# Rotated queries and keys transposed in fp32, and split into fp16 halves after the transpose

## The diff under test

The addition on GpSimd writes `roped` wider: the keys of each head twice, then the queries once, so that six blocks of 64 columns lie side by side. TensorE transposes four pieces of it in fp32, which fill the bank. ScalarE copies the high parts from the bank into `stack` in fp16, the queries' part with 64 partitions. VectorE subtracts these from the bank, and writes the keys' low part to `aug` and the queries' low part to partitions 64 to 127 of `stack`, before it releases the bank. The remaining copy of a high part, from `stack` to `aug`, is made by DMA in two transfers per unit, for which TensorE waits at the start of the unit. The fp16 tile `halves` and its three writers are gone.

```diff
-        halves = sb("halves", [P, 2, HALVES], F16)
+        roped = sb("roped", [P, 2, 6, D], F32)
...
+            def queries(n, b, half):
+
+                sp.wait_ge(tp_free, before_pack(n, 4 * half + 3) + 1)
+                sp.dma_start(aug[0:64, b, 0:2, 512 * half:512 * half + 512],
+                             stack[0:64, b, 2:4, 512 * half:512 * half + 512]).then_inc(query_copied, 16)
+
             def max_row(n, b):
 
+                queries(n, b, 0)
+                queries(n, b, 1)
...
                 if not (isinstance(g, int) and g < 2):
-                    pool.wait_ge(lo_ready, g - 1)
-                nc.gpsimd.tensor_tensor(roped[:, t % 2], rope_a[:, t % 2], rope_b[:, t % 2],
+                    pool.wait_ge(pack_tp, g - 1)
+                nc.gpsimd.tensor_tensor(roped[:, t % 2, 2:6].rearrange("p (h c) d -> p h c d", h=2),
+                                        rope_a[:, t % 2, 2:4].unsqueeze(2).to_broadcast([P, 2, 2, D]),
+                                        rope_b[:, t % 2, 2:4].unsqueeze(2).to_broadcast([P, 2, 2, D]), ALU.add)
+                nc.gpsimd.tensor_tensor(roped[:, t % 2, 0:2], rope_a[:, t % 2, 0:2], rope_b[:, t % 2, 0:2],
                                         ALU.add).then_inc(roped_ready, 1)
...
-            def keys_twice(n, t):
...
-            def stacks(n, b, t):
+            def highs(n, b, t):
 
                 act.wait_ge(pack_tp, BT * n + t + 1)
-                nc.scalar.activation(stack[:, b, :, t * P:(t + 1) * P],
-                                     tp16[:, 0:512].rearrange("p (a t) -> p a t", a=4), ACT.Copy)
-                nc.scalar.activation(aug[0:64, b, :, t * P:(t + 1) * P],
-                                     tp16[0:64, 256:768].rearrange("p (a t) -> p a t", a=4),
-                                     ACT.Copy).then_inc(tp_free, 1)
+                tok = slice(t * P, (t + 1) * P)
+                nc.scalar.activation(stack[:, b, 0:2, tok], tp_ps[:, 0:256].rearrange("p (a t) -> p a t", a=2), ACT.Copy)
+                nc.scalar.activation(stack[0:64, b, 2:4, tok], tp_ps[0:64, 256:512].rearrange("p (a t) -> p a t", a=2),
+                                     ACT.Copy).then_inc(high_ready, 1)
...
             def pack(n, t):
 
-                i = t % 2
-                pe.wait_ge(lo_ready, BT * n + t + 1)
-                pe.wait_ge(twice_ready, BT * n + t + 1)
+                pe.wait_ge(roped_ready, BT * n + t + 1)
                 w = before_pack(n, t)
                 if not (isinstance(w, int) and w == 0):
                     pe.wait_ge(tp_free, w)
-                for hh in range(2):
-                    k, q = K_AT[hh], Q_AT[hh]
-                    nc.tensor.transpose(tp16[:, hh * P:(hh + 1) * P], halves[:, i, k:k + 2 * D], ident16[:])
-                    nc.tensor.transpose(tp16[:, (2 + hh) * P:(3 + hh) * P], halves[:, i, q:q + 2 * D], ident16[:])
-                    mm = nc.tensor.transpose(tp16[0:D, (4 + hh) * P:(5 + hh) * P],
-                                             halves[:, i, k + 2 * D:k + 3 * D], ident16[:])
+                for i, a in enumerate((2, 4, 0, 1)):
+                    mm = nc.tensor.transpose(tp_ps[:, i * P:(i + 1) * P],
+                                             roped[:, t % 2, a:a + 2, :].rearrange("p a d -> p (a d)"), ident[:])
                 mm.then_inc(pack_tp, 1)
...
             def unit(n, p, b, prev, nxt):
 
+                pe.wait_ge(query_copied, 32 * (n + 1))
                 pe.wait_ge(mrow_ready, 32 * (n + 1))
...
-            def high(n, t):
...
-            def low(n, t):
...
+            def lows(n, b, t):
+
+                dve.wait_ge(high_ready, BT * n + t + 1)
+                tok = slice(t * P, (t + 1) * P)
+                nc.vector.tensor_tensor(aug[0:64, b, 2:4, tok], tp_ps[0:64, 0:256].rearrange("p (a t) -> p a t", a=2),
+                                        stack[0:64, b, 0:2, tok], ALU.subtract)
+                nc.vector.tensor_tensor(stack[64:128, b, 2:4, tok], tp_ps[0:64, 256:512].rearrange("p (a t) -> p a t", a=2),
+                                        stack[0:64, b, 2:4, tok], ALU.subtract).then_inc(tp_free, 1)
...
             def unit(n, b, prev, nxt):
                 for s in range(SLOTS):
...
                         for i in MAX_AT.get(s, ())[1:]:
                             maximum(n + 1, i)
-                        if split is not None:
-                            low(n + 1, split)
+                        if s in PACK_AT:
+                            lows(n + 1, 1 - b, PACK_AT[s])
```

More of the change, by code:

```diff
@@ L92 @@
     SIDE += [("max", i) for i in MAX_AT.get(_s, ())[1:]]
-Q_AT = [0, 5 * D]
-K_AT = [2 * D, 7 * D]
-HALVES = 10 * D
 TP_USES = BT + 1 + 2
@@ L231, in attention @@
         rope_b = sb("rope_b", [P, 2, 4, D], F32)
-        roped = sb("roped", [P, 2, 4, D], F32)
+        roped = sb("roped", [P, 2, 6, D], F32)
         maskf = rope_a[:, 0].rearrange("p (m a) d -> p m (a d)", m=2)
-        halves = sb("halves", [P, 2, HALVES], F16)
         stack = sb("stack", [P, B, 4, S], F16)
@@ L270, in attention @@
         qkv_ready, rope_terms, roped_ready = sm("qkv_ready"), sm("rope_terms"), sm("roped_ready")
-        hi_ready, lo_ready, twice_ready = sm("hi_ready"), sm("lo_ready"), sm("twice_ready")
+        high_ready, query_copied = sm("high_ready"), sm("query_copied")
         vhi_ready, qkv_free = sm("vhi_ready"), sm("qkv_free")
@@ L409, in value_high @@
                                      ACT.Copy).then_inc(vhi_ready, 1)
-            def keys_twice(n, t):
[L413 to L416, removed]
-            def stacks(n, b, t):
-                act.wait_ge(pack_tp, BT * n + t + 1)
-                nc.scalar.activation(stack[:, b, :, t * P:(t + 1) * P],
-                                     tp16[:, 0:512].rearrange("p (a t) -> p a t", a=4), ACT.Copy)
-                nc.scalar.activation(aug[0:64, b, :, t * P:(t + 1) * P],
-                                     tp16[0:64, 256:768].rearrange("p (a t) -> p a t", a=4),
-                                     ACT.Copy).then_inc(tp_free, 1)
+            def highs(n, b, t):
+                act.wait_ge(pack_tp, BT * n + t + 1)
+                tok = slice(t * P, (t + 1) * P)
+                nc.scalar.activation(stack[:, b, 0:2, tok], tp_ps[:, 0:256].rearrange("p (a t) -> p a t", a=2), ACT.Copy)
+                nc.scalar.activation(stack[0:64, b, 2:4, tok], tp_ps[0:64, 256:512].rearrange("p (a t) -> p a t", a=2),
+                                     ACT.Copy).then_inc(high_ready, 1)
             def exps(n, s):
@@ L452, in unit @@
                         if s in PACK_AT:
-                            stacks(n + 1, 1 - b, PACK_AT[s])
-                        if s - 1 in PROJECT_AT:
-                            keys_twice(n + 1, PROJECT_AT[s - 1])
+                            highs(n + 1, 1 - b, PACK_AT[s])
                         if s == MAX_ROWS_AT:
@@ L462, in _ @@
                     value_high(0, 0, t)
-                if 1 <= t <= BT:
-                    keys_twice(0, t - 1)
                 if t < NP_ - 1:
@@ L467, in _ @@
                 if t >= 2:
-                    stacks(0, 0, t - 2)
+                    highs(0, 0, t - 2)
             act.wait_ge(s_wo, 16)
@@ L682, in rope_products @@
                                         ALU.mult).then_inc(rope_terms, 1)
[L684 to L690, removed]
-            def high(n, t):
[L693 to L697, removed]
-            def low(n, t):
-                dve.wait_ge(hi_ready, BT * n + t + 1)
-                nc.vector.tensor_tensor(places(t, 1), rotated(t), places(t, 0), ALU.subtract).then_inc(lo_ready, 1)
+            def lows(n, b, t):
[5 more added lines that the diff above has]
+                                        stack[0:64, b, 2:4, tok], ALU.subtract).then_inc(tp_free, 1)
             def value_low(n, b, t):
@@ L745, in unit @@
                 for s in range(SLOTS):
-                    now, split, late = (PROJECT_AT.get(s - i) for i in range(3))
+                    now, late = PROJECT_AT.get(s), PROJECT_AT.get(s - 2)
                     if nxt:
@@ L753, in unit @@
                             value_low(n + 1, 1 - b, late)
-                        if split is not None:
-                            high(n + 1, split)
                     if prev and s in CONTEXT_AT:
@@ L781, in _ @@
                     value_low(0, 0, t - 1)
-                    high(0, t - 1)
-                    low(0, t - 1)
+                if 2 <= t <= BT + 1:
+                    lows(0, 0, t - 2)
                 for i in range(NMP):
```

## The program it belongs to

```python
h = jnp.take(W, x, axis=0)
# attention on _layernorm(h)
qkv = jnp.einsum('bsh,hf->bsf', x, wqkv).reshape(b, s, 3, H, D)
q, k, v = (qkv[:, :, 0], qkv[:, :, 1], qkv[:, :, 2])
q = rope_alternate(q, pos)
k = rope_alternate(k, pos)
q = q / jnp.sqrt(jnp.float32(D)).astype(q.dtype)
logits = jnp.einsum('bqhd,bkhd->bhqk', q, k)
causal = jnp.where(jnp.tril(jnp.ones((s, s), dtype=bool))[None, None], 0.0, NEG_INF)
probs = jax.nn.softmax(logits + causal, axis=-1)
ctx = jnp.einsum('bhqk,bkhd->bqhd', probs, v).reshape(b, s, H * D)
return jnp.einsum('bsf,fh->bsh', ctx, wo)
...
h = h + _L0_ffn_ref(_layernorm(h, axis=-1), ...)
```

## Baseline

| what | value |
|---|---|
| measured, median of three runs | 1237.84 us |
| span of the profiled execution | 1236.3 us |
| TensorE matmuls busy over the span | 959.5 us (78%) |
| VectorE busy | 831.7 us (67%) |
| ScalarE busy | 687.2 us (56%) |
| GpSimd busy | 578.5 us (47%) |
| TensorE, VectorE, ScalarE, GpSimd busy in 60 to 470 us | 347.04, 323.46, 276.88, 225.98 us of 410 |
| granted TensorE clock in 60 to 470 us | 0.94 |
| from `halves` split to transposed copies, mean of one: high, low, keys again, into stack, into aug | 845, 677, 309, 601, 583 ns |

### One profiled run, no edit

One profiled execution on the slowest core, in us unless ns is written; L12 is line 12 of the kernel. 1 busy time (PEld: TensorE's weight loads), 2 busy tenths in 40 slices (PEclk: granted clock), 3 DMA queues, 4 the chain that ended last, 5 costly groups with the idle time before them and its releaser, 6 DMA issues. The chain is left out here.

```text
span 1236.3 us, 29387 instructions
## 1 busy us (share of the span) xinstructions
PE 959.5 (78%) x9298; PEld 652.3 (53%) x9299; DVE 831.7 (67%) x1867; ACT 687.2 (56%) x1638; POOL 578.5 (47%) x644
## 2 busy tenths in 40 slices
PE   1669889889888889798898898876003999999990
PEld 1325555555555555455555555556001777777770
DVE  6778789589689688697697697746850444444444
ACT  3647668567577567576576577666541233322320
POOL 6426556456456465465466465665682111111110
PEclk9959999899899899999899899985555999999995
DMA  5123000000000000000000000113581111111106
GB/s 210 63 75 94 2 1 2 2 2 2 2 2 2 2 2 1 2 2 1 3 2 1 3 2 1 59 38 96 170 295 60 39 43 43 38 38 43 43 26 208
DMA packets 30798, 53.08 MB, mean 43 GB/s; under 512 B 3600, under 2 KB 25360, under 8 KB 30192
## 3 DMA queue, kind: packets, MB, share of 16 engines
q1 hardware_dynamic: 24416, 38.14, 9.9%
q0 software_dynamic: 4176, 11.43, 2.6%
q10 hardware_dynamic: 2112, 2.10, 0.5%
HBM read 35.03 MB, written 16.55 MB: 42 GB/s over the span
## 5 line engine op out<-in xcount | busy, mean ns | idle before, releaser
L348 POOL TENSOR_TENSOR probs<-p,probs 128x512 f16<-128x512 f32 (+3 forms) x384 | 348.5, 927 | 80.2 <-ACT probs L433 80.0
L432 ACT ACTIVATE p<-bank 128x512 f32<-128x512 f32 (+3 forms) x384 | 188.2, 490 | 100.4 <-PE bank L554 77.6
L713 DVE TENSOR_REDUCE mx<-bank 128x1 f32<-128x512 f32 (+3 forms) x384 | 202.9, 547 | 25.9 <-PE bank L535 18.6
L356 POOL TENSOR_TENSOR roped<-rope_a,rope_b 128x256 f32<-128x256 f32 x128 | 92.9, 726 | 264.2 <-DVE rope_b L680 264.2
L433 ACT ACTIVATE probs<-bank 128x512 f16<-128x512 f32 (+3 forms) x384 | 189.5, 493 | 0.0
L502 PE MATMUL bank<-w_in,xT 128*128 (+1 forms) x768 | 160.8, 350 | 1.7 <-DVE v L705 1.1
L549 PE MATMUL bank<-stack 128*128 128x512 f16 (+3 forms) x384 | 130.7, 340 | 28.1 <-issue 20.7
L1162 POOL DMA_INDIRECT choice_y<-y_sb,store_index x39 | 37.4, 959 | 230.7 <-DVE y_sb L1238 230.7
L532 PE MATMUL bank<-stack 128*128 128x512 f16 (+3 forms) x384 | 126.9, 339 | 19.3 <-DVE mx L713 17.1
L570 PE MATMUL bank<-v,probs 128*128 128x65 f16 x3456 | 128.5, 195 | 4.5 <-POOL probs L348 4.5
L551 PE MATMUL bank<-aug 65*128 65x512 f16 (+3 forms) x384 | 131.0, 343 | 0.0
(11 more groups left out here) (149 smaller groups left out, 1825.3 us busy)
## 6 DMA issues: line engine op xcount, KB each, us to landing
w_in<-gate SPq DMA_DIRECT2D x8, 704.0 KB, 5.2
w_in<-up SPq DMA_DIRECT2D x8, 704.0 KB, 5.3
w_in<-down SPq DMA_DIRECT2D x8, 640.0 KB, 5.8
slot_x<-zeros SPq DMA_DIRECT2D x1, 5011.5 KB, 22.1
x_in<-slot_x SPq DMA_DIRECT2D x39, 128.5 KB, 2.1
y_choices<-choice_y SPq DMA_DIRECT2D x8, 512.0 KB, 6.8
probs<-wqkv SPq DMA_DIRECT2D x1, 3072.0 KB, 10.9
out<-h ACTq DMA_DIRECT2D x4, 512.0 KB, 5.1
```

The lines of the kernel that those rows point to most:

```text
L348: nc.gpsimd.tensor_tensor(p16[1][:, s // NPC, c:c + w], p32[:, s % RING, 0:w], p16[0][:, s // NPC, c:c + w], ALU.subtract).then_inc(plo_do ...
L356: nc.gpsimd.tensor_tensor(roped[:, t % 2], rope_a[:, t % 2], rope_b[:, t % 2], ALU.add).then_inc(roped_ready, 1)
L432: nc.scalar.activation(p32[:, s % RING, 0:w], st_ps[s % 2][:, 0:w], ACT.Exp)
L713: nc.vector.reduce_max(mx[:, hf, 8 * hh + qt:8 * hh + qt + 1], side_ps[bank][:, 0:w], AX.X).then_inc(side_free, 1)
```

## On the chip

The kernel now needs 6.1% less time.

The changed kernel takes 1162.07 us, the median of four runs (1160.85 to 1163.31), against 1236.33 us for the kernel before on the same chip. The ratio is 0.939, with a 95% interval of 0.9364 to 0.9416.

A forecast was written before the change was run, and what follows sets the result against it. The prediction took TensorE to set the pace in the attention units, busy for 347 of 410 us. From 1238 us it took 43 us of transposes and 5 us of waiting for the split: 1190 us, range 1168 to 1220 us.

The forecast's parts named there:

- The term for TensorE's work: Attention tiles' transposes: 0.77 us falls to 0.43 us, 0.34 us less for each of 128 tiles, 43 us in all.
- VectorE's term: Split per tile: 1.52 us goes, two subtractions of about 0.41 us come; no time for it in the sum.
- the wait for the split: TensorE before the transposes: some 19 us of waiting over the attention, of which 5 us was counted as gain.
- the wait for VectorE's subtraction of the context's low part: TensorE's waits for the context's low part: expected to stay, with no gain counted.
- The rival: Bank held through two copies and two subtractions: TensorE waits 0.7 us longer per tile, adding 90 us, 1285 us; slower 7%.
- GpSimd's added sum: GpSimd, per tile: an addition of some 0.47 us, for which it has room.
- the copies of the queries by DMA: DMA copies for a unit: said to run slots before the unit that needs them; no time counted.

## Review

### Why the prediction was right in direction and too small in size

**What the change did.** Six fp16 transposes of split halves became four fp32 transposes of the unsplit sum, and VectorE now makes the low parts from the PSUM bank. The time fell from 1236 to 1162 us. The forecast was 1190 us, with a range of 1168 to 1220 us.

**The main cause: two nearly full engines were relieved together.** The change lightened TensorE by 0.32 us and VectorE by 0.69 us per tile, net, by the lengths of their operations. Measured on the changed kernel, 0.33 us of TensorE work per tile given back costs 31 us (1193 us); 0.70 us of VectorE work in operations that read PSUM costs 37 us (1199 us); both cost 50 us (1212 us), of a gain of 75 us. Each engine's relief is worth more when the other is relieved too: TensorE's is worth 31 us with VectorE light and 13 us with VectorE loaded (1212 less 1199). The kernel before, with only its six transposes put in an order that takes 0.54 us instead of 0.77, says the same from the other side: 29 us less TensorE work brought 13 us.

**The term for TensorE's work was right as work.** The prediction took 0.77 less 0.43 us per tile from two stretches of the timeline, 43 us in all; the trace after shows 0.32 us, 41 us in all. It was read as if TensorE alone set the pace, so that all of it would reach the time, and that did not hold: this work given back cost 31 us with VectorE light and 13 us with VectorE loaded. So this term stood in the sum for more time than the work was worth alone, and by luck made up for part of the term that was missing.

**The step that failed is VectorE's term.** The prediction called TensorE the pace setter, since it was busy for 347 of 410 us and VectorE for 323, worked out that VectorE would shed 1.52 and gain 0.82 us per tile, and put that relief at nothing; the only term beside TensorE's work was 5 us for the wait for the split. VectorE's load alone measures 37 us. An average hid it. In the kernel before, VectorE was busy for 91 to 100% of each of the last six twelfths of a unit, counted from one transpose of the maxima to the next, and for 20 and 36% of the first two, where it has little to do for the tiles. TensorE was at 85 to 96% in five of those six, and at 64% in the last. An engine that idles at one end of a unit and is full at the other is not slack where it is full.

**What made VectorE that full.** The old split read its input from SBUF while GpSimd was at work there. In the kernel before, the low part took 409 ns clear of GpSimd's operations and 848 ns under them; the cast 282 and 935 ns. It is not a gradual slowing. In the timeline of the kernel before, from 300 us on, a low part starts at 299.90 us under a GpSimd operation that ends at 300.55 us, and ends 0.28 us later; the one at 303.99 us starts clear of GpSimd:

```profile
299.59 0.96 POOL L348 TENSOR_TENSOR probs<-p,probs 128x384 f16<-128x384 f32 x1
...
299.90 0.93 DVE L701 TENSOR_TENSOR halves<-roped,halves 128x256 f16<-128x256 f32 x1
...
303.99 0.41 DVE L701 TENSOR_TENSOR halves<-roped,halves 128x256 f16<-128x256 f32 x1
```

All 83 low parts of that trace that started while a GpSimd operation had over 150 ns left ended 279 to 285 ns after that operation's end, and all 98 such casts 147 to 153 ns after it. So VectorE was held until GpSimd's operation was done, and the hold counts as busy time. By the means of all 128 tiles (846 and 740 ns) the holds made up some 114 us of the length of these operations in the kernel before, an estimate: 128 x (846 - 282 + 740 - 409) ns. The new low parts read the PSUM bank as their fp32 source and took 413 and 418 ns, whatever GpSimd did, although they too read one tile from SBUF. Clear of GpSimd the old pair takes 282 + 409 = 691 ns and the new one 831 ns, so all of VectorE's relief is holds that went, and none of it is less work. No run gave the old split a time or a source clear of GpSimd and left the rest as it was. The Trainium skill, "GPSIMD Engine Reference", section "Specifications", says that GpSimd's SBUF interfaces are shared with VectorE, with contention for VectorE instructions that have two SBUF inputs or run in a 2-port mode; the traces here agree for the subtraction with two SBUF inputs (409 against 848 ns). The cast has one SBUF input and is held as well; whether it ran in such a mode no run shows. With a cast of this kind put back into the changed kernel, unwaited by TensorE, the kernel took 1242 us; with a subtraction, 1261 us, at 0.93 and 1.07 us per operation.

**The wait for the split was not the prize.** The prediction counted 5 us for transposes that no longer stand behind VectorE's split. TensorE's idle time before the transposes fell by 2.47 us per unit (2.51 to 0.04), but 0.91 us came back before the maxima. Only 1.36 us of it was the wait for the split. The other 1.15 us was the wait for VectorE's subtraction of the context's low part, which must release the bank first; the prediction expected that wait to stay. It went, some 17 us in 15 units. VectorE makes that low part in its order soon after the split, in one unit after a cast of 0.90 and a subtraction of 1.02 us, and the wait came back to 0.62 us per unit with the cast put back at the split's place and to 0.24 us with both loads given back elsewhere. With the cast in place it made no difference whether TensorE waited for it (1243 against 1242 us), and a wait for VectorE's turn without the load cost 4 us (1216 against 1212 us), within the spread. In these pairs TensorE lost about the same time whether or not that wait was there.

**The rival did not come about.** The bank is held through two copies and two subtractions, and TensorE waits for the second subtraction 2.6 us in 500, not 0.7 us per tile. GpSimd's added sum (454 ns per tile) shows no wait on TensorE in the list of 200 to 700 us. TensorE's idle time at the start of a unit, where it waits for the copies of the queries by DMA, is 1.55 us where it was 1.66.

**What stays open.** With both loads given back the kernel takes 1212 us and not 1236, so some 25 us are not attributed. The two profiled executions are 33 us apart. On TensorE a unit has 2.24 us more idle time before the transposes in the kernel before, 0.91 us less before the maxima, and 0.67 us more in its other matmuls; what causes the difference is open. The executions differ there in four ways that no run separated. VectorE is busy for 36.82 us per unit against 37.37 in the kernel before, at most 8 us in all. ScalarE is busy for 28.2 against 32.7 us. VectorE idles 1.45 us more per unit in the kernel before, partly for the rotated sum and the maxima. And the granted TensorE clock is at its half level (1.2 GHz) for 32 us of the 15 periods against 56 us in the kernel before, where the matmuls of a unit other than the transposes take 0.67 us more; that is 10 us at most. Whether the clock is a cause or follows from the work was not tried. Nor was the place of VectorE's load: the 0.70 us given back stood away from the split, so that nothing long ran just ahead of the transposes and of the context's low part.

### What to carry to other kernels

Before a saving is priced, look at the busy share of each engine in the stretch where the change acts and not over the stage: two engines at 85 and 79% on average can both be full where it matters, and relieving only the busier one then returned 13 us for 29 us of its work. Where VectorE and GpSimd both work on SBUF, compare the shortest and the mean duration of each VectorE group. Where the spread is wide, see whether the long ones end a fixed time after a GpSimd operation: then most of their length is a hold, and the same work with its fp32 source in PSUM may cost less although it is not less work, as here (0.83 against 1.52 us). An experiment that gives a load back has to use operations whose measured duration is that of the load.

### What the runs showed of the hardware

Mixing widths among transposes was dear. In the kernel before, a start follows a piece of 128 output partitions after 0.05 us when both are that wide, and 0.15 to 0.18 us pass around a piece of 64:

```profile
202.18 0.22 PE L518 MATMUL bank<-ident,halves 128*128 128x128 f16 x1
202.33 0.24 PE L519 MATMUL bank<-ident,halves 128*64 128x128 f16 x1
202.51 0.23 PE L517 MATMUL bank<-ident,halves 128*128 128x128 f16 x1
202.57 0.22 PE L518 MATMUL bank<-ident,halves 128*128 128x128 f16 x1
```

Putting the two narrow pieces last cut the six from 0.77 to 0.54 us. Four fp32 transposes took 0.43 us, 0.11 us each, about twice a wide fp16 one, so 0.23 of the 0.34 us that the change saved per tile on TensorE could be had by the order alone, and not by the number of pieces. The other surprise is the hold: a VectorE cast of 128x256 from SBUF took from 0.28 to 1.24 us in one and the same program, and ended about 0.15 us after the GpSimd operation that ran when it started.
